# A post-norm attention and mixture-of-experts kernel: VectorE without epsilon sums, queue counts and one comparison, and with the copy of the transposed x1 that ScalarE made

## The chip, the cores and the metric

The kernel runs on one core of a Trainium2 chip. The metric is the device time of one execution in microseconds (us). The core has TensorE (PE in the profile, with its weight loads shown apart as PEld), VectorE (DVE), ScalarE (ACT), GpSimd (POOL) and SyncE (SP), each with its own instruction stream; they wait for each other through semaphores.

## The reference, cut to what matters

Each of the 32 x 256 tokens (128 features) is normalised, projected to q, k and v, and attends in two windows of three neighbours with 16 heads. The result passes a projection, a second norm and a GELU layer, and is added to the input and normalised to x1. A gate then picks two of eight experts for each token; their output and that of a shared expert are added, and the sum is normalised.

```python
def layer_norm(x, g, b, eps=1e-06):
    m = x.mean(-1, keepdims=True)
    v = ((x - m) ** 2).mean(-1, keepdims=True)
    return (x - m) / jnp.sqrt(v + eps) * g + b
...
x = layer_norm(input_feature, g1, b1)
q = x @ Wq + bq
k = x @ Wk + bk
v = x @ Wv + bv
out_f = local_attn(windows(q, False), windows(k, False), windows(v, False))[:, :, 1, :]
out_r = local_attn(windows(q, True), windows(k, True), windows(v, True))[:, :, 1, :]
out = jnp.concatenate([out_f, out_r], axis=2) @ Wfb + bfb
out = layer_norm(out + x, g2, b2)
return jax.nn.gelu(out @ Wo + bo, approximate=False)
...
logits = xt @ gate_w.T
scores = jax.nn.softmax(logits.astype(jnp.float32), axis=1).astype(x.dtype)
top_scores, sel = jax.lax.top_k(scores, TOP_K)
...
for e in range(NUM_EXPERTS):
    m = (eid == e)[:, None]
    xe = jnp.where(m, routed_in, 0.0)
    h = jax.nn.silu(xe @ w1[e]) * (xe @ w3[e])
    out_routed = out_routed + jnp.where(m, h @ w2[e], 0.0)
```

Each of the two parts (attention, experts) is called once, as `x = _layernorm(x + part(x))`, with an epsilon of 1e-05.

## The kernel before

There are two parts. The first (some 0 to 284 us) makes x1 and sorts the tokens into queues in DRAM, one queue for each of the 28 pairs of experts (`PAIRS`). The second (284 to 533 us) takes 92 blocks of 128 queued tokens through their experts. The change lies in the first part and in the short plan between the two.

**The first part is one software pipeline of 25 turns** (t = 0 to 24) over 17 groups of 4 x 128 tokens. Each engine runs its own `body(t, r)` once for each turn, in the order in which the code stands, and in one turn it works on several groups of different age: `xin` statistics of group t, q, k and v of t-1, attention scores of t-2, the weighted values of t-3, the second norm of t-4, GELU of t-5, and the gate of t-7 and t-8. On VectorE, ScalarE, TensorE and GpSimd turns 9 to 16 are a loop of four turns that runs twice; the turns before and behind it are written out. No scheduler stands behind this: the order on an engine is that of the code, and semaphores (`s_...`, counted by `done`, `hub`) tie the engines together.

The names that the change touches, in the order of a turn:

- `variances` (L737): the means and variances of up to three norms go to `ln_mv` (kind 0: input, 1: second norm, 2: x1). VectorE then adds the epsilons of all three in one instruction: `ln_ve` (L741).
- `inverse_roots` on ScalarE: a logarithm `ln_log` (L903), an exponential `ln_rs` (L907). VectorE makes `ln_nb` (L760) of it, and with both ScalarE writes the normalised tiles `xh` (L926), `x1g` (L936) and `yh` (L976).
- `x1T` (L962): TensorE transposes x1 into the PSUM bank `ps_t0` (L1110), ScalarE copies it to SBUF, and TensorE multiplies it with the gate's weights (L1135) into `ps_logit`, which lies in the bank `ps_s`.
- The gate on VectorE: `top` and `top8i` (the highest logits and their places), `bit` and `code` (the pair as a number), two `below` comparisons (L619, L620), `hot` (L625: one where the token's pair is), then `csum` (L630) and `carry` (L635), which count each pair's tokens so far, and `score`, `larger` and x1's last columns (L651 to L662).
- The places on TensorE in the next turn: six matmuls into `ps_pos` (L1081 and L1040), of `hot`, of `base` and of `carry`; VectorE reads them as `hpos` (L667) and `slot` (L674), by which GpSimd scatters the rows (L470).
- GpSimd also weights the values (`pv`, L481) and adds the residual (`r`, L493).

After the last turn one matmul of `carry` gives the counts of all queues; from them VectorE works out `pad_at` and the plan of the blocks.

Of the kernel before, what the change touches and what calls it, by code (L numbers as in the profile page):

```python
# [67 lines left out]
def constants():  # L68
# [41 lines left out]
def build(nc, a, test=None):  # L110
    with ExitStack() as ctx:
# [70 lines left out]
        ln_ve = sb("ln_ve", [P, 2, 3, G])  # L182
# [13 lines left out]
        hot = sb("hot", [P, G, PAIRS], BF16)  # L196
# [3 lines left out]
        csum = sb("csum", [P, PAIRS])  # L200
        carry = sb("carry", [P, 2, PAIRS], BF16)
# [11 lines left out]
        ps_logit = ps_s_flat[:, 0:G * E].rearrange("p (g e) -> p g e", g=G)  # L213
        ps_pos = ps_s_flat[:, G * E:G * E + G * PAIRS].rearrange("p (g j) -> p g j", g=G)
# [10 lines left out]
        s_obn, s_bn, s_agg, s_ve, s_log, s_rs, s_nb = (sem("s_" + n) for n in ("obn", "bn", "agg", "ve", "log", "rs", "nb"))  # L225
# [12 lines left out]
        s_csum, s_carry, s_pos, s_hpos, s_slot = (sem("s_" + n) for n in ("csum", "carry", "pos", "hpos", "slot"))  # L238
# [17 lines left out]
        n_j = sb("n_j", [P, PAIRS])  # L256
# [101 lines left out]
        TABLE, PLAN = 2, 13  # L358
# [87 lines left out]
        def _(pool):  # L446
# [6 lines left out]
            pool.memset(carry[:, 0], 0.0).then_inc(s_init, 1)  # L453
# [63 lines left out]
        def _(dve):  # L517
# [24 lines left out]
            dve.wait_ge(s_init, 10)  # L542
            dve.wait_ge(s_const, 4)

# [87 lines left out]
            def gate_carry(h, rh):  # L632
# [62 lines left out]
            def statistics(t, r):  # L695
# [3 lines left out]
                if isinstance(t, int) and t >= HUB:  # L699
                    gate_hot_places(t - 8)  # L700
# [10 lines left out]
                if gate:  # L711
                    gate_hot_places(t - 8)
# [13 lines left out]
            def variances(t, r, parts):  # L726
# [8 lines left out]
                for kind in parts:  # L735
                    for i in range(G):
                        ins = dve.bn_aggr(ln_mv[:, r2, kind, i], ln_st[:, kind, i])  # L737
                ins.then_inc(s_agg, 1)
                dve.wait_ge(s_agg, hub(t))
                wait(dve, s_rs, hub(t - 2) if not isinstance(t, int) or t >= 2 else 0)  # L740
                dve.tensor_tensor(ln_ve[:, r2], ln_mv[:, r2, :, :, 1], eps3.rearrange("p (k g) -> p k g", k=3),  # L741
                                  ALU.add).then_inc(s_ve, 1)

            def body(t, r):
# [20 lines left out]
                if gate:  # L765
# [6 lines left out]
                    gate_hot(h)  # L772
# [446 lines left out]
```

## Time and profile before

| what | value |
|---|---|
| time, median of 3 runs | 532.59 us (531.39 to 534.85) |
| the profiled execution: its time, its span | 534.44 us, 532.6 us |
| busy, share of the span | PE 87%, PEld 73%, DVE 69%, ACT 63%, POOL 48% |
| mean granted clock of TensorE | 0.937 of full speed |
| chain that ended last, by engine | PE 57%, DVE 16%, issue 11%, ACT 8%, POOL 3%, DMA 3% |

The shares are means over two parts with different limits. Between 100 and 202 us, in the middle of the first part, DVE, ACT and PE are each busy for over nine tenths of the time, and the chain of work that ended last runs on DVE there; in the second part it runs on PE. The change touches the first part alone, so what counts is a turn of the pipeline there.

### The profile page before, as it was taken

How to read it: one execution, taken by the hardware profiler on the slowest of the kernel's cores; microseconds unless marked ns; L12 is line 12 of the kernel's file. 1: busy time of each engine (PE TensorE's matmuls, PEld its weight loads, DVE VectorE, ACT ScalarE, POOL GpSimd, SP SyncE). 2: the span in 40 equal slices, each digit the busy share in tenths (PEclk: the TensorE clock that was granted, in tenths of full speed). 3: DMA queues.
4: the chain of work that ended last, by engine and by line, in shares of the span. 5: the costliest groups of instructions: out<-in, count | busy, mean ns of one | idle time of the engine just before them, and what ended most of it. 6: DMA issues, size and time to landing. Idle time of an engine off the chain costs nothing.

```text
span 532.6 us, 12482 instructions
## 1 busy us (share of the span) xinstructions
PE 465.4 (87%) x3010; PEld 389.3 (73%) x3011; DVE 367.7 (69%) x1704; ACT 336.5 (63%) x874; POOL 255.1 (48%) x262
## 2 busy tenths in 40 slices
PE   3678999999989999787658999999999999999940
PEld 0455777878878888575534988998998998999940
DVE  4476687999979998944361666766767667667650
ACT  0445499999989999766421655655565656565620
POOL 1022344466665666663561055455454454554552
PEclk9998999999998999877559999999999999999985
DMA  6321011122211111000013223212121121111000
GB/s 213 113 67 39 22 39 41 46 73 87 68 49 48 46 45 48 27 20 22 27 51 98 62 79 86 50 49 64 41 53 53 41 56 52 47 53 49 14 1 1
DMA packets 27913, 28.51 MB, mean 54 GB/s; under 512 B 5402, under 2 KB 21542, under 8 KB 27738
## 3 DMA queue, kind: packets, MB, share of 16 engines
q1 hardware_dynamic: 21866, 18.96, 12.6%
q0 software_dynamic: 4992, 8.54, 4.8%
q10 hardware_dynamic: 1008, 0.47, 0.3%
q8 instruction: 17, 0.28, 0.2%
q14 instruction: 30, 0.25, 0.2%
HBM read 17.47 MB, written 12.31 MB: 56 GB/s over the span
## 4 chain that ended last, share of the span: by engine, by line
PE 57%; DVE 16%; issue 11%; ACT 8%; POOL 3%; DMA 3%; SPq 0%; DVEq 0%; POOLq 0%; ACTq 0%
PE ps_kv L1174 8%; PE ps_kv L1175 7%; PE ps_z L1196 6%; PE ps_s L1190 4%; PE ps_s L1188 4%; PE ps_q L1176 4%; PE ps_s L1189 4%; PE ps_y L1176 4%; PE ps_y L1040 4%; DVE ln_st L692 4%; DVE sc L568 3%; PE ps_kv L1126 2%; PE ps_t L1181 2%; DMA x_both<-in_L_attn_input_feature 2%; DVE ln_mv L737 2%
## 5 line engine op out<-in xcount | busy, mean ns | idle before, releaser
L510 POOL DMA_INDIRECT out<-xs x92 | 91.6, 995 | 77.0 <-DVE xs L871 55.5
L481 POOL TENSOR_TENSOR pv<-kv,prob 128x512 f32<-128x512 f32 x51 | 53.9, 1083 | 92.1 <-DVE prob L687 92.1
L1009 ACT ACTIVATE xsT<-ps_t 128x128 f32<-128x128 f32 x92 | 25.5, 277 | 97.7 <-PE ps_t L1181 97.7
L470 POOL DMA_INDIRECT queue_dram<-x1g,slot x64 | 62.8, 981 | 21.8 <-issue 16.7
L845 DVE TENSOR_TENSOR xs<-xs,ps_s 128x128 f32<-128x128 f32 x92 | 26.5, 288 | 63.5 <-PE ps_s L1190 61.2
L1174 PE MATMUL ps_kv<-wall,xsT 128*128 128x256 f32 x184 | 55.9, 386 | 1.5 <-ACT xsT L1009 0.9
L1175 PE MATMUL ps_kv<-wall,xsT 128*128 x184 | 54.8, 379 | 0.0
L1022 ACT ACTIVATE hidT<-ps_z 128x384 f32<-128x384 f32 x92 | 45.1, 490 | 5.0 <-PE ps_z L1196 1.6
L505 POOL TENSOR_TENSOR o_rs<-o_ve,minus_half 128x4 f32<-128x4 f32 x23 | 24.0, 1042 | 49.6 <-DVE o_ve L865 49.6
L1196 PE MATMUL ps_z<-packed,hid 128*128 128x128 f32 x276 | 45.2, 273 | 0.0
L1175 PEld LDWEIGHTS ps_kv<-wall,xsT 128*128 128x128 f32 x184 | 34.9, 190 | 4.8
L1040 PE MATMUL ps_y<-packed,at 128*128 128x128 f32 x256 | 37.9, 309 | 0.0
L1040 PEld LDWEIGHTS ps_y<-packed,at 128*128 128x128 f32 x256 | 34.6, 218 | 4.1 <-issue 4.1
L1188 PE MATMUL ps_s<-wall,hidT 128*128 128x128 f32 x184 | 35.8, 277 | 1.2 <-ACT hidT L1022 1.2
L837 DVE TENSOR_TENSOR hid<-silu,ps_kv 128x128 f32<-128x128 f32 x92 | 26.5, 288 | 13.7 <-ACT silu L1017 10.4
L1190 PE MATMUL ps_s<-wall,hidT 128*128 x184 | 35.6, 276 | 0.0
L1189 PE MATMUL ps_s<-wall,hidT 128*128 x184 | 35.6, 275 | 0.0
L1126 PE MATMUL ps_kv<-packed,xT 128*128 128x256 f32 x136 | 34.0, 396 | 1.6 <-ACT xT L951 1.6
L1016 ACT ACTIVATE silu<-ps_kv,xs 128x128 f32<-128x128 f32 x92 | 34.2, 371 | 0.0
L1188 PEld LDWEIGHTS ps_s<-wall,hidT 128*128 128x128 f32 x184 | 27.9, 192 | 8.2 <-ACT hidT L1022 1.6
L493 POOL TENSOR_TENSOR r<-gz,x_both 128x512 f32<-128x512 f32 x16 | 20.3, 1267 | 27.6 <-ACT gz L956 27.6
L1196 PEld LDWEIGHTS ps_z<-packed,hid 128*128 128x128 f32 x276 | 33.2, 142 | 0.0
(163 smaller groups left out, 1234.9 us busy)
## 6 DMA issues: line engine op xcount, KB each, us to landing
x_both<-in_L_attn_input_feature SPq DMA_DIRECT2D x31, 256.0 KB, 2.8
xs<-queue_dram SPq DMA_DIRECT2D x92, 66.0 KB, 1.8
wall<-in_experts SPq DMA_DIRECT2D x1, 1728.0 KB, 10.9
out<-xs POOLq DMA_INDIRECT x92, 2.3
queue_dram<-pad SPq DMA_DIRECT2D x22, 66.0 KB, 1.6
queue_dram<-x1g,slot POOLq DMA_INDIRECT x64, 2.7
packed<-in_packed SPq DMA_DIRECT2D x1, 674.5 KB, 3.9
queue_dram<-pad ACTq DMA_DIRECT2D x7, 66.0 KB, 2.1
```

The costliest lines, as they stand in the source:

```text
L470: pool.indirect_dma_start(queue_dram, bass.IndirectOffsetOnAxis(ap=slot[:, rg % 2, i:i + 1], axis=0), x1g[:, rg, i], None).then_inc(s_queu ...
L481: ins = pool.tensor_tensor(pv[:, j].rearrange("p g (h d) -> p g h d", h=HEADS), kv[:, G * rg + j:G * rg + j + G, 1].rearrange("p g (h d) - ...
L510: pool.indirect_dma_start(out_rows, bass.IndirectOffsetOnAxis(ap=xs[:, k, WHERE:WHERE + 1].bitcast(U32), axis=0), xs[:, k, 0:D], None, bou ...
L1022: act.activation(hidT[:, rb % 2], ps_hT[:, 0:3], ACT.Identity).then_inc(s_hidT, 1)
L1040: return pe.matmul(out, lhsT, rhs, start=False, stop=stop, skip_group_check=True)
L1126: mm = pe.matmul(ps_kv[:, i].rearrange("p k d -> p (k d)"), xT[:, rg, i], wqkv[:, D:3 * D], start=True, stop=True, skip_group_check=True)
L1174: pe.matmul(ps_ha[q][:, 0:2], xsT[:, q], wall[:, E, 0:2], start=True, stop=True, skip_group_check=True)
L1175: pe.matmul(ps_ha[q][:, 2:4], xsT[:, q], up(ea), start=True, stop=True, skip_group_check=True)
L1188: pe.matmul(ps_o, hidT[:, q, 0], wall[:, E, 2], start=True, stop=False)
L1189: pe.matmul(ps_o, hidT[:, q, 1], down(ea), start=False, stop=False)
L1190: pe.matmul(ps_o, hidT[:, q, 2], down(eb), start=False, stop=True).then_inc(s_omm, 1)
L1196: mm = pe.transpose(ps_hT[:, k], hid[:, rb % 2, k], ident)
```

## The change

VectorE loses four instructions of a turn and gets one:

- the epsilon sum `ln_ve` goes. ScalarE takes the logarithm straight from the variances in `ln_mv`, with the epsilon as the bias; since there are two epsilons, it takes two instructions for the one;
- `csum` and `carry` go. `hot` has two buffers, and `ps_pos` is no longer begun anew in each turn: TensorE goes on adding to it, for the group before (a new matrix `rest`, ones less `tri`, and ones) and for the new group. That is eight matmuls in a turn for six;
- the two `below` comparisons become one, which reads the pair of indices in turned order;
- the copy of `x1T` out of PSUM moves from ScalarE, where it stood behind GELU and the table load that follows it, to VectorE, between `ln_mv` and `sc` (`gate_input`).

The logits move to the bank `ps_t0` that x1 was copied from, and TensorE waits for `s_topi` before it writes to that bank again. TensorE's loop holds turns 10 to 17. The queue counts come from `ps_pos` by four small matmuls, and VectorE reads them there with no copy `n_j` first.

```diff
+            def gate_input(h, rh):
+
+                apart(dve, done(h, 1))
+                dve.wait_ge(s_x1t, done(h, 1))
+                wait(dve, s_logit, done(h - 2, 1))
+                dve.tensor_copy(x1T[:, rh % 2], ps_t0[:]).then_inc(s_x1T, 1)
+
...
-                i0, i1 = top8i[:, :, 0], top8i[:, :, 1]
-                dve.tensor_tensor(below[:, :, 0], i0, i1, ALU.is_lt)
-                dve.tensor_tensor(below[:, :, 1], i1, i0, ALU.is_lt).then_inc(s_below, 1)
...
+                second = top8i[:, :, 1:2]
+                other = bass.AP(second.tensor, second.offset, [list(second.ap[0]), list(second.ap[1]), [-1, TOPK]])
+                dve.tensor_tensor(below[:], top8i[:, :, 0:TOPK], other, ALU.is_lt).then_inc(s_below, 1)
...
-            def gate_count(h):
-                dve.wait_ge(s_hot, done(h, 1))
-                dve.tensor_reduce(csum[:], hot[:].rearrange("p g j -> p j g"), AX.X, ALU.add).then_inc(s_csum, 1)
...
-                dve.wait_ge(s_csum, done(h, 1))
-                dve.tensor_tensor(carry[:, rh % 2], carry[:, 1 - rh % 2], csum[:], ALU.add).then_inc(s_carry, 1)
...
-                dve.wait_ge(s_agg, hub(t))
-                wait(dve, s_rs, hub(t - 2) if not isinstance(t, int) or t >= 2 else 0)
-                dve.tensor_tensor(ln_ve[:, r2], ln_mv[:, r2, :, :, 1], eps3.rearrange("p (k g) -> p k g", k=3),
-                                  ALU.add).then_inc(s_ve, 1)
...
+                if gate:
+                    gate_input(h, rh)
                 if soft:
                     scores(g)
...
-                act.wait_ge(s_ve, hub(t))
-                act.activation(ln_log[:], ln_ve[:, r % 2], ACT.Ln).then_inc(s_log, 1)
+                act.wait_ge(s_agg, hub(t))
+                act.activation(ln_log[:, 0:2], ln_mv[:, r % 2, 0:2, :, 1], ACT.Ln, bias=eps_attn)
+                act.activation(ln_log[:, 2], ln_mv[:, r % 2, 2, :, 1], ACT.Ln, bias=eps_out).then_inc(s_log, 1)
...
-                g, rg = t - 7, (r - 7) % RING
-                if runs(g, 1):
-                    act.wait_ge(s_x1t, done(g, 1))
-                    wait(act, s_logit, done(g - 2, 1))
-                    act.activation(x1T[:, rg % 2], ps_t0[:], ACT.Identity).then_inc(s_x1T, 1)
...
+                        pe.wait_ge(s_hpos, done(g - 1, 1))
+                        add(ps_pos, rest[:], last, False)
+                        for i in range(1, G):
+                            add(ps_pos[:, 0:i], ones[:], last[:, i:i + 1].to_broadcast([P, i, PAIRS]), False)
                     for i in range(G - 1):
-                        add(ps_pos[:, i + 1:G], ones[:], hot[:, i:i + 1].to_broadcast([P, G - 1 - i, PAIRS]), False)
-                    add(ps_pos, ones[:], base[:].unsqueeze(1).to_broadcast([P, G, PAIRS]), False)
-                    add(ps_pos, ones[:], carry[:, 1 - rg % 2].unsqueeze(1).to_broadcast([P, G, PAIRS]), True).then_inc(s_pos, 1)
+                        add(ps_pos[:, i + 1:G], ones[:], now[:, i:i + 1].to_broadcast([P, G - 1 - i, PAIRS]), False)
+                    add(ps_pos, tri[:], now, True).then_inc(s_pos, 1)
...
-                    wait(pe, s_x1T, done(t - 8, 1))
+                    wait(pe, s_topi, done(t - 8, 1))
...
+                    wait(pe, s_topi, done(g - 1, 1))
```

Where instructions stand, at three places of a turn in the loop. First VectorE, from the variances to the scores, before (a row is the line, the operation, the tile written and the tiles read, the shape, and the semaphores waited for):

```order
L737 BN_AGGR ln_mv<-ln_st 128x2 [waits s_bn,s_init]
L737 BN_AGGR ln_mv<-ln_st 128x2 x11
L741 TENSOR_TENSOR ln_ve<-ln_mv,packed 128x12 [waits s_rs,s_agg]
L568 TENSOR_REDUCE sc<-prod 128x192 [waits s_prod]
L760 SCALAR_TENSOR_TENSOR ln_nb<-ln_mv,ln_rs 128x12 [waits s_yh,s_x1,s_xh,s_rs]
L581 TENSOR_REDUCE smax<-sc 128x64 [waits s_sc]
```

The epsilon sum stands between the variances and the scores. The same place after the change:

```order
L732 BN_AGGR ln_mv<-ln_st 128x2 [waits s_bn,s_init]
L732 BN_AGGR ln_mv<-ln_st 128x2 x11
L593 COPY x1T<-ps_t 128x512 [waits s_logit,s_x1t,s_init]
L565 TENSOR_REDUCE sc<-prod 128x192 [waits s_prod]
L754 SCALAR_TENSOR_TENSOR ln_nb<-ln_mv,ln_rs 128x12 [waits s_yh,s_xh,s_x1,s_rs,s_agg]
L578 TENSOR_REDUCE smax<-sc 128x64 [waits s_sc]
```

The copy has taken its place, and it waits for TensorE's transposes of this turn (`s_x1t`), which the epsilon sum did not. Next ScalarE, from the table load behind GELU to the second norm's tile, before:

```order
L957 ACT_TABLE_LOAD
L962 ACTIVATE x1T<-ps_t 128x512 [waits s_logit,s_x1t]
L902 REGISTER_ALU
L903 ACTIVATE ln_log<-ln_ve 128x12 [waits s_ve]
L907 ACTIVATE ln_rs<-ln_log 128x12 [waits s_nb,s_log]
L970 ACTIVATE at<-ps_t,packed 128x512 [waits s_y,s_atmm]
L976 ACTIVATE yh<-ps_y,ln_nb,ln_rs 128x128 [waits s_yt,s_nb]
```

The copy of x1T stands ahead of the inverse roots, and its `s_x1t` wait as well. The same place after:

```order
L948 ACT_TABLE_LOAD
L892 REGISTER_ALU
L893 ACTIVATE ln_log<-ln_mv,packed 128x8 [waits s_agg]
L894 ACTIVATE ln_log<-ln_mv,packed 128x4
L898 ACTIVATE ln_rs<-ln_log 128x12 [waits s_nb,s_log]
L956 ACTIVATE at<-ps_t,packed 128x512 [waits s_y,s_atmm]
L962 ACTIVATE yh<-ps_y,ln_nb,ln_rs 128x128 [waits s_yt,s_nb]
```

The copy is gone and the logarithm is two. Last TensorE's places, behind the transposes of yh, before:

```order
L1074 MATMUL ps_z<-packed,yh 128x128 [waits s_gz,s_yh]
L1081 MATMUL ps_s<-hot,tri 128x112 [waits s_carry,s_hot]
L1040 MATMUL ps_s<-hot,ones 128x84
L1040 MATMUL ps_s<-hot,ones 128x56
L1040 MATMUL ps_s<-hot,ones 128x28
L1040 MATMUL ps_s<-base,ones 128x112
L1040 MATMUL ps_s<-carry,ones 128x112
L1091 MATMUL ps_t<-packed,xh 128x128 [waits s_x1T,s_xh]
```

Six matmuls in a row end with the counts in `carry`. After:

```order
L1060 MATMUL ps_z<-packed,yh 128x128 [waits s_gz,s_yh]
L1026 MATMUL ps_s<-hot,rest 128x112 [waits s_hpos,s_hot]
L1026 MATMUL ps_s<-hot,ones 128x28
L1026 MATMUL ps_s<-hot,ones 128x56
L1026 MATMUL ps_s<-hot,ones 128x84 x2
L1026 MATMUL ps_s<-hot,ones 128x56
L1026 MATMUL ps_s<-hot,ones 128x28
L1026 MATMUL ps_s<-hot,tri 128x112
L1084 MATMUL ps_t<-packed,xh 128x128 [waits s_topi,s_xh]
```

They are eight, all of `hot`, and the transposes of xh behind them wait for the reading of the logits (`s_topi`) in place of x1T.

## Rows read from the trace of the kernel before

**Rows 1.** Turns in the loop: stretch, length, each engine's busy time, clock, DMA share, GB/s.
```profile
100.42:113.36 12.94, 12.15 (x90) 10.00 (x89) 12.49 (x62) 11.95 (x25) 8.48 (x9) 1.00 0.20 63
113.36:125.90 12.54, 11.89 (x89) 10.00 (x89) 12.21 (x62) 11.97 (x25) 8.30 (x9) 1.00 0.20 65
...
153.43:166.30 12.87, 11.09 (x72) 9.44 (x70) 11.63 (x62) 9.68 (x23) 7.20 (x7) 0.87 0.17 53
...
178.58:190.74 12.16, 11.98 (x89) 10.06 (x89) 11.92 (x63) 11.75 (x25) 8.23 (x9) 1.00 0.14 44
```

**Rows 2.** Timeline of one turn (start, length), and one ln_ve of turn 9.
```profile
179.38 1.74 DVE L562 TENSOR_TENSOR prod<-ps_q,kv 128x1536 f32<-128x1536 f32 x1
...
180.07 0.60 PE L1110 MATMUL ps_t<-packed,x1g 128*128 128x128 f32 x4
...
181.36 1.27 POOL L493 TENSOR_TENSOR r<-gz,x_both 128x512 f32<-128x512 f32 x1 [0.81 <-ACT gz L956]
181.96 0.69 DVE L741 TENSOR_TENSOR ln_ve<-ln_mv,packed 128x12 f32<-128x12 f32 x1
182.58 1.74 DVE L568 TENSOR_REDUCE sc<-prod 128x192 f32<-128x1536 f32 x1
...
L741 DVE TENSOR_TENSOR ln_ve<-ln_mv,packed x1: 1149/1149/1149, 103.8 to 103.8; 128x12 f32<-128x12 f32 x1
```

**Rows 3.** Timeline of the same turn, the gate's part on VectorE.
```profile
186.29 0.16 DVE L619 TENSOR_TENSOR below<-top8i 128x4 f32<-128x4 uint32 x1
186.37 0.16 DVE L620 TENSOR_TENSOR below<-top8i 128x4 f32<-128x4 uint32 x1
...
188.09 0.31 DVE L630 TENSOR_REDUCE csum<-hot 128x28 f32<-128x112 bf16 x1
188.32 0.54 DVE L682 RECIPROCAL rden<-den 128x64 f32<-128x64 f32 x1
...
188.80 0.17 DVE L635 TENSOR_TENSOR carry<-carry,csum 128x28 bf16<-128x28 bf16 x1
188.92 0.17 DVE L658 TENSOR_TENSOR larger<-below,score 128x8 f32<-128x8 f32 x1
```

**Rows 4.** Timeline, a copy-sized VectorE instruction of turn 18.
```profile
216.03 0.73 DVE L549 SCALAR_TENSOR_TENSOR kv<-kv_bias,packed,kv 128x512 f32<-128x512 f32 x1
```

**Rows 5.** Timeline of the same turn as rows 2, ScalarE.
```profile
182.59 0.60 ACT L962 ACTIVATE x1T<-ps_t 128x512 f32<-128x512 f32 x1
...
183.09 0.20 ACT L903 ACTIVATE ln_log<-ln_ve 128x12 f32<-128x12 f32 x1
...
184.43 1.50 ACT L976 ACTIVATE yh<-ps_y,ln_nb,ln_rs 128x128 f32<-128x128 f32 x4 [0.32 <-DVE ln_nb L760]
```

**Rows 6.** Timeline of TensorE, from one product with yT to the next.
```profile
178.76 0.39 PE L1033 MATMUL ps_z<-bias,ones 3*128 3x512 bf16 x1 [0.36 <-ACT yT L945]
...
189.64 0.21 PE L1040 MATMUL ps_s<-base,ones 128*128 128x112 bf16 x1
...
189.68 0.21 PE L1040 MATMUL ps_s<-carry,ones 128*128 128x112 bf16 x1
...
191.00 0.38 PE L1033 MATMUL ps_z<-bias,ones 3*128 3x512 bf16 x1 [0.22 <-ACT yT L945]
```

**Rows 7.** Timeline of VectorE where the loop's second pass begins.
```profile
152.05 0.87 DVE L692 BATCH_NORM_STATS2 ln_st<-x_both 128x6 f32<-128x128 f32 x4 [2.79 <-issue]
```

**Rows 8.** Timeline of the turns behind the loop, 18 to 22.
```profile
219.13 0.17 DVE L741 TENSOR_TENSOR ln_ve<-ln_mv,packed 128x12 f32<-128x12 f32 x1
...
247.78 1.06 PE L1135 MATMUL ps_s<-packed,x1T 128*128 128x8 f32 x8 [2.16 <-ACT x1T L962]
...
255.02 1.06 PE L1110 MATMUL ps_t<-packed,x1g 128*128 128x128 f32 x4
...
257.17 0.60 ACT L962 ACTIVATE x1T<-ps_t 128x512 f32<-128x512 f32 x1
...
263.92 0.60 ACT L962 ACTIVATE x1T<-ps_t 128x512 f32<-128x512 f32 x1 [1.20 <-PE ps_t L1110]
```

More of the change, by code:

```diff
@@ L138, in build @@
         ones = sb("ones", [P, P], BF16)
+        rest = sb("rest", [P, P], BF16)
         base = sb("base", [P, PAIRS], BF16)
@@ L199, in build @@
         larger = sb("larger", [P, G, TOPK])
-        csum = sb("csum", [P, PAIRS])
-        carry = sb("carry", [P, 2, PAIRS], BF16)
         hpos = sb("hpos", [P, G, PAIRS])
@@ L212, in build @@
         ps_s_flat = ps_s_bank[:].rearrange("p g d -> p (g d)")
-        ps_logit = ps_s_flat[:, 0:G * E].rearrange("p (g e) -> p g e", g=G)
-        ps_pos = ps_s_flat[:, G * E:G * E + G * PAIRS].rearrange("p (g j) -> p g j", g=G)
+        ps_logit = ps_t0[:, 0, 0:G * E].rearrange("p (g e) -> p g e", g=G)
+        ps_pos = ps_s_flat[:, 0:G * PAIRS].rearrange("p (g j) -> p g j", g=G)
         s_w, s_bias, s_kvb = sem("s_w"), sem("s_bias"), sem("s_kvb")
@@ L223, in build @@
         s_xres = sems("s_xres", RING)
-        s_obn, s_bn, s_agg, s_ve, s_log, s_rs, s_nb = (sem("s_" + n) for n in ("obn", "bn", "agg", "ve", "log", "rs", "nb"))
+        s_obn, s_bn, s_agg, s_log, s_rs, s_nb = (sem("s_" + n) for n in ("obn", "bn", "agg", "log", "rs", "nb"))
         s_xh, s_xt, s_xT = sem("s_xh"), sem("s_xt"), sem("s_xT")
@@ L237, in build @@
         s_bit, s_code, s_below, s_larger = (sem("s_" + n) for n in ("bit", "code", "below", "larger"))
-        s_csum, s_carry, s_pos, s_hpos, s_slot = (sem("s_" + n) for n in ("csum", "carry", "pos", "hpos", "slot"))
+        s_pos, s_hpos, s_slot = (sem("s_" + n) for n in ("pos", "hpos", "slot"))
         s_meta = sem("s_meta")
@@ L541, in _ @@
             dve.tensor_copy(base[:], kst[:, K_BASE:K_BASE + PAIRS]).then_inc(s_const, 1)
-            dve.wait_ge(s_init, 10)
+            dve.wait_ge(s_init, 9)
             dve.wait_ge(s_const, 4)
+            dve.tensor_tensor(rest[:], ones[:], tri[:], ALU.subtract).then_inc(s_const, 1)
             def edge(g):
@@ L663, in gate_meta, with gate_hot_places @@
                                   ALU.max).then_inc(s_meta, 1)
-            def gate_hot_places(h):
+            def gate_hot_places(h, rh):
                 dve.wait_ge(s_pos, done(h, 1))
-                dve.tensor_tensor(hpos[:], hot[:], ps_pos, ALU.mult).then_inc(s_hpos, 1)
+                dve.tensor_tensor(hpos[:], hot[:, rh % 2], ps_pos, ALU.mult).then_inc(s_hpos, 1)
             def gate_slots(h, rh):
@@ L798, in _ @@
             dve.wait_ge(s_count, 1)
[L799 to L800 removed]
             with nc.allow_low_precision(reason="whole numbers below 2 ** 24"):
[L802 to L803 removed]
+                dve.tensor_copy(pad_at[:], ps_pos[:, 0]).then_inc(s_tab, 1)
+                dve.tensor_tensor(nblk_u[:, 0], ps_pos[:, 0], kst[:, K_FIRST:K_FIRST + PAIRS], ALU.subtract).then_inc(s_plan, 1)
                 dve.wait_ge(s_plan, 1)
@@ L1079, in body @@
                     pe.wait_ge(s_hot, done(g, 1))
-                    wait(pe, s_carry, done(g - 1, 1))
-                    pe.matmul(ps_pos, tri[:], hot[:], start=True, stop=False, skip_group_check=True)
+                    now, last = hot[:, rg % 2], hot[:, 1 - rg % 2]
+                    if isinstance(g, int) and g == 1:
+                        pe.matmul(ps_pos, ones[:], base[:].unsqueeze(1).to_broadcast([P, G, PAIRS]),
+                                  start=True, stop=False, skip_group_check=True)
+                    else:
+                        pe.wait_ge(s_hpos, done(g - 1, 1))
+                        add(ps_pos, rest[:], last, False)
+                        for i in range(1, G):
+                            add(ps_pos[:, 0:i], ones[:], last[:, i:i + 1].to_broadcast([P, i, PAIRS]), False)
                     for i in range(G - 1):
-                        add(ps_pos[:, i + 1:G], ones[:], hot[:, i:i + 1].to_broadcast([P, G - 1 - i, PAIRS]), False)
-                    add(ps_pos, ones[:], base[:].unsqueeze(1).to_broadcast([P, G, PAIRS]), False)
-                    add(ps_pos, ones[:], carry[:, 1 - rg % 2].unsqueeze(1).to_broadcast([P, G, PAIRS]), True).then_inc(s_pos, 1)
+                        add(ps_pos[:, i + 1:G], ones[:], now[:, i:i + 1].to_broadcast([P, G - 1 - i, PAIRS]), False)
+                    add(ps_pos, tri[:], now, True).then_inc(s_pos, 1)
                 g, rg = t - 1, (r - 1) % RING
@@ L1132, in body @@
                     pe.wait_ge(s_x1T, done(g, 1))
-                    wait(pe, s_hpos, done(g - 1, 1))
                     for i in range(G):
@@ L1146, in body @@
                     keep_warm(6)
-            pipeline(pe, body, NG + 8)
-            pe.wait_ge(s_carry, NG - 1)
+            pipeline(pe, body, NG + 8, 2 * RING + 2)
             pe.wait_ge(s_hpos, NG - 1)
-            pe.matmul(ps_s_flat[:, 0:PAIRS], ones[:], carry[:, (NG - 1) % 2], start=True, stop=True).then_inc(s_count, 1)
+            add(ps_pos[:, 0], rest[:], hot[:, (NG - 1) % 2, 0], False)
+            for i in range(1, G):
+                mm = add(ps_pos[:, 0], ones[:], hot[:, (NG - 1) % 2, i], i == G - 1)
+            mm.then_inc(s_count, 1)
             keep_warm(7, ps_q)
```

37 lines of the change are left out of this document (14 added, 23 removed).

## The prediction

> **What bounds the kernel now.** I read the busy time turn by turn first, because the shares of the page are means over two different parts. In the loop's turns VectorE, ScalarE and TensorE are all busy for some 11.7 to 12 of 12.16 us [rows 1]. A change that relieves one of three such engines gives the distance to the second. So I asked the timeline what each of them waits for.
>
> VectorE waits for nothing in a settled turn, but one of its instructions is longer than it should be. `ln_ve` adds twelve numbers per partition. In turn 18 it takes 0.17 us [rows 8], in the settled turn 0.69 us, and in turn 9 it takes 1.149 us [rows 2]. In the settled turn it ends at 182.65, where GpSimd's `r`, which started at 181.36 for 1.27 us, ends as well (182.63) [rows 2]. So I read `ln_ve` as held until GpSimd's tensor instruction is through. Other instructions are not: `prod`, which reads one operand from PSUM, takes 1.74 us beside GpSimd's weighting, and the reduction `sc` takes the same 1.74 us [rows 2].
>
> The Trainium skill has this in "SBUF — State Buffer", where it lists the two sides of the memory: VectorE and GpSimd have one pair of ports in common, locked for a whole instruction, and VectorE wants it with two SBUF inputs. By that rule the trace agrees, and the new copy, whose one input is in PSUM, would not be held.
>
> ScalarE waits 0.32 us in the settled turn, for `ln_nb` [rows 5]. TensorE waits 0.22 us, for yT, between the product at 178.76 and that at 191.00 [rows 6]. Its own work in a turn is therefore 12.24 - 0.22 = 12.02 us.
>
> **The change part by part.** VectorE first, in start-to-start times of the settled turn, since instructions overlap by a little.
>
> - `ln_ve` gives back 182.58 - 181.96 = 0.62 us [rows 2].
> - One `below` gives 0.08 us, the distance of the two starts [rows 3].
> - `csum` gives 188.32 - 188.09 = 0.23 us [rows 3].
> - `carry` gives between 0 and 0.12 us (188.92 - 188.80) [rows 3]. I take 0: it lies in the time in which `larger` waits for the score.
> - The copy of 128 x 512 costs between 0.58 us (a third of `prod`: 1.74 x 512 / 1536) [rows 2] and 0.73 us (an instruction of that size, with three operands) [rows 4]. I take 0.65 us long and 0.60 to the next start, by the one that also reads PSUM.
>
> The sum is 0.60 - 0.62 - 0.08 - 0.23 = -0.33 us. VectorE's turn would be 11.83 us.
>
> The Trainium skill speaks against the move itself: "Perfetto Trace Analysis", in its part on Scalar and DVE operations, offloads work from a saturated VectorE to ScalarE, and this change goes the other way. By its overheads (about 125 ns for VectorE on PSUM, 51 ns for ScalarE) the copy would start its successor about 0.07 us later than on ScalarE, after 0.57 us, and the sum would be -0.36 us, an estimate from that page; no run so far shows such a copy on VectorE.
>
> ScalarE loses the copy, 183.09 - 182.59 = 0.50 us, and gains a second logarithm. That costs between 0.10 us (half of the 0.20 us that the one takes) and 0.38 us (a quarter of the four `yh`, which also read a bias and a scale from SBUF) [rows 5]. I take 0.25 us. Its turn is 12.16 - 0.32 - 0.50 + 0.25 = 11.6 us.
>
> TensorE gains two matmuls. The last two of `ps_pos` start 0.04 us apart [rows 6]; I take 0.09 us for the two. Its turn is 12.02 + 0.09 = 12.1 us. New waits do not delay it: `s_topi` is raised before `s_hot`, for which TensorE waited earlier in the turn anyway.
>
> So VectorE's relief is mostly cut off by TensorE. A settled turn goes from 12.16 to 12.1 us. **The loop:** turn 9 goes from 12.94 to 12.1 us, turn 10 from 12.54 to 12.1 [rows 1]: -0.84 and -0.44. Four settled turns give -0.05 each, -0.2. Turns 12 and 13 I leave as they are. Between them VectorE stands for 2.79 us with nothing that the profile shows [rows 7], and turn 13 takes 12.87 us with a granted clock of 0.87 [rows 1]; the change touches no cause of that. The loop gives -1.5 us.
>
> **The wait that comes in.** The copy waits for the transposes of x1, and behind it on VectorE stand `sc`, `ln_nb` and the whole gate. In the settled turn the transposes end at 180.67, 1.3 us before the copy's place [rows 2]. In turn 8, the first with a gate, it is about even. I cost it at nothing in the loop; without that cover it costs as much as TensorE is late.
>
> **The turns behind the loop.** In turn 18 `ln_ve` is not held (0.17 us [rows 8], 0.09 to the next start), so the copy in its place delays `sc` and `ln_nb` by 0.60 - 0.09 = +0.5 us, and TensorE waits for that chain. In turns 19 and 20 the chain goes through ScalarE: GELU, table load, x1T, inverse roots. Without x1T, with the second logarithm, each gives -0.25 us. So far that is 0. In turn 20 TensorE also stands 2.16 us for x1T at the logits [rows 8], which wait for the table load; after the change they come first, and the gate's exponential on ScalarE no longer comes late: -0.3 us. In turn 21 the transposes end at 255.02 + 1.06 = 256.08, but x1T starts at 257.17, behind the table load [rows 8]: -1.0 us more. From turn 22 on x1T waits for the transposes (1.20 us [rows 8]), so either engine would start at the same time; the copy is 0.05 us longer in two turns: +0.1. At the end `csum` leaves the path to the last slots: -0.2 us. Sum: -1.4 us.
>
> **The rest.** In turns 0 to 7, which have no x1T, ScalarE pays for the second logarithm, and the epsilon sum's 0.09 us leaves the path: 0 within 0.5 us. `rest` is made in VectorE's first wait for data. The plan lies beside the last scatters. The second part is unchanged.
>
> In all -1.5 - 1.4 = -2.9 us. The profiled execution is 534.44 us with a span of 532.6; the same loss leaves 531.5 there. Against the median of 532.59, which I forecast, it leaves **529.7 us**.
>
> **The rivals.** *TensorE is no floor.* Its matmuls' ends are modelled, and some of what I count as its work may be waiting in disguise. Then VectorE's 11.83 us set the turn: -1.1 and -0.7 us in turns 9 and 10, six others at -0.33, -2.0; with -1.4 behind the loop -5.2 us, **527.4 us**. If the stall at 152 us were absorbed by an engine that is ahead, another 1 us would go. For it: VectorE waits for nothing in those turns. Against it: TensorE's 12.0 us come out of two successive turns.
>
> *The gain is given back.* The loop's turns settle where they are, by TensorE or by the copy waiting for transposes that come later once VectorE is ahead, and only the drain's -1.4 us stays, less 0.5 in the first turns where ScalarE has two logarithms: about **531.7 us**. For it: slack of a few tenths on every engine.
>
> *The copy is held like the sum it replaces.* If GpSimd's `r` holds the copy too, it starts in the settled turn at 181.96, waits until 182.63 and takes 0.60 us behind that: 0.65 us more than I counted. VectorE's turn becomes 11.83 + 0.65 = 12.5 us, +0.3 in six turns, and turns 9 and 10 gain nothing: +1.9 us. Behind the loop `r` runs in the copy's place in turns 19 to 21, so that gain goes and turn 18's +0.5 stays: +2.4 us, **535.0 us**, slower. It decides as soon as a copy that starts beside `r` ends more than 0.7 us later. Against it: `prod` and `sc` are not held [rows 2].
>
> **How the numbers follow.** Chances: the forecast 0.47, TensorE no floor 0.25, given back 0.16, the copy held 0.12. The second logarithm (0.15 us in some ten turns on ScalarE's chain) and the copy (0.1 us) move each by about 1 us, and three runs of this kernel lie 3.5 us apart. The range reaches from 526.0 us, beyond the second case, to 534.4 us, just below the last: about 2 in 10 are outside. A measurement of this kernel tells about 1% (5.3 us) from no change. Below 527.3 us lies nearly half of the second case and little of the first: 0.19. Above 537.9 us lies the tail of the last: 0.05. Within 1%: 0.76.
>
> **What would show it.** Right: no VectorE instruction in that place that ends with `r`; a copy of 0.6 to 0.7 us; turns 9 to 11 of about 12.1 us, all alike; ScalarE waiting about 0.5 us for `ln_nb`; TensorE waiting less than 0.15 us for yT; in turn 21 the copy right behind the transposes. Wrong: turns under 12 us (no floor), copies above 1 us (held), or idle time on VectorE ahead of the copy. Another stretch of low granted clock, of which turn 13 shows one, would break the sum from outside it.

## The result, and the profile after

The changed kernel takes **524.73 us** (median of four runs, 523.72 to 525.06), the kernel before 532.66 us beside it. The ratio is 0.9844, with a 95% interval of 0.9808 to 0.9879. It is faster, by 6 to 10 us; 529.7 us were forecast, and the time lies below the range. The profiled execution takes 524.44 us with a span of 522.6 us, 10.0 us less than that of before.

Lines of the page after: the busy time of TensorE, the clock that it was granted in the 40 slices, and the two queues that bring instructions (packets, MB, share).

```profile
PE 458.9 (88%) x3042; PEld 384.7 (74%) x3043; DVE 365.2 (70%) x1649; ACT 335.1 (64%) x881; POOL 255.0 (49%) x261
PEclk9998999999999999797569999999999999999985
q8 instruction: 17, 0.28, 0.2%
q14 instruction: 24, 0.20, 0.1%
```

The clock and the second of these queues before, to compare:

```profile
PEclk9998999999998999877559999999999999999985
q14 instruction: 30, 0.25, 0.2%
```

The windows of the same turns as in [rows 1], here from one `prod` to the next, so turns 9, 10, 13 and 15:

```profile
101.44:113.81 12.37, 12.37 (x96) 10.61 (x96) 11.74 (x59) 12.14 (x26) 8.44 (x9) 1.00 0.21 66
113.81:125.78 11.97, 11.81 (x91) 9.79 (x90) 11.64 (x60) 11.35 (x24) 8.46 (x9) 1.00 0.20 68
150.09:162.13 12.04, 11.92 (x92) 10.12 (x93) 11.70 (x59) 11.64 (x25) 8.01 (x8) 1.00 0.18 53
174.10:185.97 11.87, 11.81 (x92) 10.02 (x92) 11.62 (x59) 11.54 (x25) 8.24 (x9) 1.00 0.14 45
```

Turn 13 has its full clock now, and a settled turn takes 11.87 to 11.97 us instead of 12.16. VectorE's timeline answers to [rows 2] and [rows 7]:

```profile
147.92 0.68 DVE L687 BATCH_NORM_STATS2 ln_st<-x_both 128x6 f32<-128x128 f32 x3 [0.30 <-issue]
...
164.60 0.66 DVE L593 COPY x1T<-ps_t 128x512 f32<-128x512 f32 x1
165.17 1.74 DVE L565 TENSOR_REDUCE sc<-prod 128x192 f32<-128x1536 f32 x1
```

and GpSimd's beside it:

```profile
164.41 1.27 POOL L489 TENSOR_TENSOR r<-gz,x_both 128x512 f32<-128x512 f32 x1 [1.12 <-ACT gz L947]
```

The stall of 2.79 us [rows 7] has become 0.30. The copy runs while `r` runs (164.41 to 165.68) and is not held: 0.66 us long, 0.57 to the next start.

Behind the loop the logits of x1 on TensorE answer to [rows 8]:

```profile
214.69 1.06 PE L1128 MATMUL ps_t<-packed,x1T 128*128 128x8 f32 x8 [1.91 <-DVE x1T L593]
...
227.88 0.96 PE L1128 MATMUL ps_t<-packed,x1T 128*128 128x8 f32 x8
...
237.96 1.06 PE L1128 MATMUL ps_t<-packed,x1T 128*128 128x8 f32 x8 [0.78 <-DVE x1T L593]
```

Where the 10.0 us of the two spans went, from starts of `prod` and of the logits: up to the products of turn 8 (87.70 before, 88.14 after) +0.44; from there to the products of turn 17 (203.48, 197.95) 115.78 becomes 109.81, -5.97; from there to the last logits (271.32, 260.93) 67.84 becomes 62.98, -4.86; the rest +0.40. Of the loop's -5.97, turn 12 has -2.91 (15.34 to 12.43) and turn 13 -0.88 (12.92 to 12.04), where I had forecast nothing. These are differences of two executions; the timed runs give the whole as -6.4 to -10.2 us.

### The profile page after: what moved, and what is told of

Read it like the earlier page. It is cut to its first block, busy times and chain, and to the rows that moved or that the text cites. A ratio compares the mean times of both kernels' runs of the same rounds, so it can differ in the third digit from the quotient of the medians.

```text
span 522.6 us, 12465 instructions
## 1 busy us (share of the span) xinstructions
PE 458.9 (88%) x3042; PEld 384.7 (74%) x3043; DVE 365.2 (70%) x1649; ACT 335.1 (64%) x881; POOL 255.0 (49%) x261
## 4 chain that ended last, share of the span: by engine, by line
PE 53%; ACT 19%; DVE 9%; issue 9%; POOL 4%; DMA 3%; SPq 1%; POOLq 0%; ACTq 0%; DVEq 0%
PE ps_kv L1169 8%; PE ps_kv L1170 7%; PE ps_z L1191 6%; PE ps_s L1185 4%; PE ps_s L1184 4%; PE ps_s L1183 4%; PE ps_q L1171 4%; PE ps_y L1171 4%; ACT xh L917 3%; DVE sc L565 3%; ACT x1g L927 3%; ACT yh L962 3%; POOL pv L477 2%; PE ps_kv L1120 2%; PE ps_t L1176 2%
## 5 line engine op out<-in xcount | busy, mean ns | idle before, releaser
L1026 PE MATMUL ps_y<-packed,at 128*128 128x128 f32 x256 | 34.2, 289 | 0.0
L1026 PEld LDWEIGHTS ps_y<-packed,at 128*128 128x128 f32 x256 | 31.1, 199 | 3.8 <-issue 3.8
```

Source lines behind the costliest of these rows:

```text
L1026: return pe.matmul(out, lhsT, rhs, start=False, stop=stop, skip_group_check=True)
```

## The experiments

All times in us. "Loop" is from the products of turn 8 to those of turn 17, "drain" from there to the last logits, with its granted clock, all from the profiled execution; median, and ratio to the kernel before with its 95% interval, from the timed runs.

| kernel | median | ratio | loop | drain | clock |
|---|---|---|---|---|---|
| before | 532.66 | 1 | 115.78 | 67.84 | 0.74 |
| after | 524.73 | 0.9844 (0.9808-0.9879) | 109.81 | 62.98 | 0.81 |
| b_shift | 530.59 | 0.9981 (0.9948-1.0014) | 113.24 | 67.05 | 0.77 |
| b_128 | one run, 534.91 | | 114.87 | 64.54 | 0.79 |
| a_shift | 528.91 | 0.9935 (0.9894-0.9976) | 114.55 | 65.26 | 0.76 |
| bs_ve | 527.01 | 0.9909 (0.9871-0.9948) | 110.83 | 65.71 | 0.79 |
| bs_copy | 531.31 | 0.9994 (0.9960-1.0028) | 116.60 | 62.89 | 0.81 |
| queue | 529.20 | 0.9932 (0.9899-0.9964) | 112.04 | 67.75 | 0.77 |
| ve_copy | 524.31 | 0.9849 (0.9787-0.9911) | 110.23 | 61.77 | 0.83 |
| a_act | 527.46 | 0.9912 (0.9878-0.9945) | 110.86 | 65.68 | 0.77 |
| a_less | 525.25 | 0.9868 (0.9816-0.9921) | 109.75 | 67.22 | 0.75 |
| b_warm | 529.22 | 0.9941 (0.9909-0.9974) | 115.74 | 62.22 | 0.82 |
| a_warm | 521.81 | 0.9817 (0.9747-0.9886) | 109.81 | 60.96 | 0.85 |
| a_best | 521.28 | 0.9783 (0.9719-0.9847) | 109.74 | 59.71 | 0.92 |

### The stall at the loop's back edge

VectorE's loop holds four turns and runs twice; the stall lies where it goes back. In the stall of before (149.26 to 152.05) one packet arrives on a queue that brings instructions. The packets of 149.2 to 152.1 us of before, with GB/s in 40 slices:

```profile
GB/s 0 0 0 0 0 0 0 0 0 0 0 113 0 0 0 0 0 0 0 0 0 0 0 0 0 0 0 0 0 0 0 0 0 0 0 0 0 0 0 0
...
q14 instruction: 1, 0.01, 0.8%
```

From 125 to 193 us this queue has 6 packets before and 2 after. The kernels below agree: over a whole execution the four with the stall (before, a_shift, b_128, b_warm) have 30 or 31 packets on this queue, the ten without it 24 or 25. The change takes instructions out: counted in the two programs, VectorE's loop has 307 instructions before and 296 after, and stands behind 264 others before and 252 after. So the cause could be the length or the place.

**b_shift**, **b_128** and **a_shift** move the loop and leave it as it is. The waits are met already; two become one instruction.

```diff
 b_shift, VectorE (b_128: 60 and 196; a_shift, in the changed kernel: 48 and 0)
             dve.wait_ge(s_const, 4)
+            for _ in range(60):
+                dve.wait_ge(s_const, 4)
...
+                if isinstance(t, int) and t == 2:
+                    for _ in range(60):
+                        dve.wait_ge(s_const, 4)
                 if soft:
                     products(g, rg)
```

> The kernel before with 60 waits that are already met, put on VectorE ahead of its loop, in two places where it waits for data and for q anyway; 60 instructions more there, the loop itself as it was (307 instructions). Theory 'place': VectorE's 2.79 us at 152 us are a wait for instructions at the loop's back edge, in which instruction packets land (one in 150.0 to 150.2 us); whether the first instructions of the loop are still held depends on where the loop begins. Then the stall goes (under 0.5 us), turn 13 keeps its full clock, and the time is 532.6 - 2.5 - 0.9 = about 529 us. Rival 'length': the stall comes from the number of instructions in the loop (307 before, 296 after) or from the work in it; then it stays at 2.8 us and the time is 532.6 us.

> The changed kernel with 24 instructions (waits that are already met) on VectorE ahead of its loop; the loop itself is that of the changed kernel (296 instructions). Theory 'place': the loop now begins 24 instructions later, its first instructions are gone at the back edge, and a stall of 2 to 3 us is back between turns 12 and 13, with a slower turn 13 behind it: 524.7 + 2.5 to 3.5 = 527 to 528.5 us. Rival 'length': no stall, 524.7 us.

> The kernel before with 128 instructions (waits that are already met) on VectorE ahead of its loop, where 60 took the stall away; a packet of instructions in the trace has 8,192 bytes, as many as 128 instructions of 64 bytes. Theory 'place in blocks of 256': the loop then begins 128 instructions later than in the kernel before, half a block on, and all of it is held: no stall at the back edge (0.3 us), about 529 us. Rival 'place in blocks of 128': the loop stands in its blocks just as in the kernel before, and the stall of 2.8 us is there. Rival 'length': 2.8 us too, but that has been measured against. The 98 waits ahead of the first products may delay the start by up to 2 us.

VectorE's first instruction behind the back edge, in the three kernels:

```profile
148.37 0.87 DVE L694 BATCH_NORM_STATS2 ln_st<-x_both 128x6 f32<-128x128 f32 x4 [0.29 <-issue]
```

```profile
150.36 0.87 DVE L689 BATCH_NORM_STATS2 ln_st<-x_both 128x6 f32<-128x128 f32 x4 [2.81 <-issue]
```

```profile
155.84 0.87 DVE L694 BATCH_NORM_STATS2 ln_st<-x_both 128x6 f32<-128x128 f32 x4 [2.77 <-issue]
```

60 instructions take the stall away (b_shift), 24 bring it back in the changed kernel (a_shift), and 128 put the kernel before where it was (b_128). Length is out: 307 instructions without the stall, 296 with it. So the place decides. That 128 more give the stall again and 60 do not fits a place that counts in blocks of 128 instructions; three places are few to fix the size of a block. A packet of q14 (0.20 MB by 24, on the page after) is about 8 KB.

The Trainium skill, "Runtime: NRT & Kernel Launch", in "Instruction fetch mechanics", says that a taken branch to an instruction outside the blocks held has to wait for a fetch; by that rule the trace agrees. It gives the blocks as 16 KiB, 256 instructions; b_128, half such a block on with the stall unchanged, speaks for 128 on VectorE.

In the traces the place is worth 2.54 us in the loop (b_shift against before) and 4.74 us in the changed kernel (a_shift against after). Part of that is the clock of turn 13, behind the stall: its granted clock is 0.87 in before and 0.76 in a_shift. In b_128, where it stays at 1.00, the loop is 1.63 us longer than in b_shift. The timed runs give -0.2% (-0.5 to +0.1, so -2.8 to +0.5 us) for b_shift, where 529 us were expected and 530.59 measured, and +0.9% for a_shift, as the difference of two ratios. The first is less than the trace says, but doesn't exclude it.

### VectorE, ScalarE and TensorE in a settled turn

The next kernels do parts alone. Those on the kernel before have waits as in b_shift (bs_ve and ve_copy 140 in all, which are 70 instructions, the others 120; the expectations count the instructions), and none has the stall.

**bs_ve**: no `ln_ve`, two logarithms; x1T and the queue as before.

```diff
-                dve.tensor_tensor(ln_ve[:, r2], ln_mv[:, r2, :, :, 1], ..., ALU.add).then_inc(s_ve, 1)
...
-                act.activation(ln_log[:], ln_ve[:, r % 2], ACT.Ln).then_inc(s_log, 1)
+                act.activation(ln_log[:, 0:2], ln_mv[:, r % 2, 0:2, :, 1], ACT.Ln, bias=eps3[:, 0:1])
+                act.activation(ln_log[:, 2], ln_mv[:, r % 2, 2, :, 1], ACT.Ln, bias=eps3[:, 2 * G:2 * G + 1]).then_inc(s_log, 1)
```

> One part of the change alone: the kernel before without the epsilon sum ln_ve, with the two logarithms that take epsilon as a bias; x1T stays on ScalarE, the queue sums stay. (70 waits that are already met stand on VectorE ahead of its loop, so that its loop begins where the back edge doesn't stall; to be compared with 530.6 us of the kernel before with 60 of them.) Theory 'ScalarE next': VectorE's settled turn falls from 12.16 by 0.62 to 11.54 us, but ScalarE, which keeps x1T and gains 0.25 us, has 12.16 - 0.32 + 0.25 = 12.1 us; settled turns of 12.1 us, only turns 9 and 10 gain, 529 to 530 us. Rival 'VectorE alone': settled turns fall to TensorE's 11.9 us, 527 to 528.5 us.

Settled turns take 12.08 us (from one `ln_nb` to the next, 168.67, 180.75 and 192.83). ScalarE shows no wait from 105 to 195 us, and VectorE stands ahead of `ln_nb` until ScalarE's `ln_rs` has ended (180.66), although the profile puts the wait down to "issue":

```profile
180.45 0.21 ACT L910 ACTIVATE ln_rs<-ln_log 128x12 f32<-128x12 f32 x1
...
180.75 0.17 DVE L762 SCALAR_TENSOR_TENSOR ln_nb<-ln_mv,ln_rs 128x12 f32<-128x12 f32 x1 [0.52 <-issue]
```

ScalarE is the bound, as the first theory said. But the time, 527.01 us, lies below that theory's range, and the loop gains 2.41 us on b_shift, more than turns 9 and 10 (12.28 and 12.24 us) give: turns 12 to 14, which in b_shift took 12.87, 12.41 and 12.55 us, take 12.75, 11.85 and 12.08. In those three turns of b_shift the held sum takes 0.79, 0.81 and 0.99 us, against 0.69 in the settled turn behind them. So without the stall too it costs more where VectorE has come out of step.

**bs_copy**: the copy alone.

```diff
-                    act.activation(x1T[:, rg % 2], ps_t0[:], ACT.Identity).then_inc(s_x1T, 1)
...
+                dve.tensor_copy(x1T[:, rh % 2], ps_t0[:]).then_inc(s_x1T, 1)
```

> The other part alone: the kernel before with the copy of x1T on VectorE, with the epsilon sum and the queue sums kept (60 waits that are already met ahead of VectorE's loop, as in the kernel it is to be compared with, 530.6 us). Theory 'VectorE bound': the settled turn grows by the copy's 0.6 us, from 12.16 to about 12.75 us; 8 such turns are +5 us, the drain gains 1 to 1.5; about 534 us. Rival 'absorbed': ln_ve is held until GpSimd's r ends, ScalarE ends earlier, and the copy takes the place of time that VectorE spends held: settled turns of 12.2 us or less, 529 to 530 us.

```profile
153.75:166.78 13.03, 12.07 (x91) 9.86 (x90) 12.70 (x64) 11.31 (x23) 8.01 (x8) 1.00 0.16 51
166.78:179.82 13.04, 12.26 (x92) 10.03 (x92) 12.71 (x64) 11.37 (x25) 8.29 (x9) 1.00 0.15 51
```

VectorE is the bound, as in the first theory, and the turn is 0.3 us longer than its sum. The loop loses 3.4 us on b_shift, the drain is shorter by 4.2, at a higher clock: no change in all (531.31 us), where 534 were expected.

**queue**: the queue sums and the one comparison alone (the changed kernel with the lines of bs_ve and bs_copy turned back).

> The queue sums and the one comparison alone: the changed kernel with the copy of x1T back on ScalarE and with the epsilon sum back on VectorE (60 waits that are already met ahead of VectorE's loop, so that its back edge doesn't stall; to be compared with 530.6 us of the kernel before with 60 of them). Theory 'VectorE's sum': without csum and one comparison VectorE's settled turn falls from 12.18 by 0.31 to 11.87 us, ScalarE then has 11.84, TensorE 11.9: turns of 11.9 us, -2 us in the loop, 528 to 528.5 us. Rival 'held longer': what VectorE gains it stands longer in ln_ve, which ends with GpSimd's r (0.69 us becomes 1.0 us): turns of 12.1 to 12.2 us, 530 us.

VectorE's sum and GpSimd's `r` beside it, in settled turns of b_shift and of this kernel (each with VectorE's row first):

```profile
178.11 0.69 DVE L743 TENSOR_TENSOR ln_ve<-ln_mv,packed 128x12 f32<-128x12 f32 x1
```

```profile
177.51 1.27 POOL L493 TENSOR_TENSOR r<-gz,x_both 128x512 f32<-128x512 f32 x1 [0.81 <-ACT gz L961]
```

```profile
178.58 0.88 DVE L732 TENSOR_TENSOR ln_ve<-ln_mv,packed 128x12 f32<-128x12 f32 x1
```

```profile
178.16 1.27 POOL L490 TENSOR_TENSOR r<-gz,x_both 128x512 f32<-128x512 f32 x1 [0.99 <-ACT gz L946]
```

In both the sum ends with `r`, within 0.03 us (178.80 and 178.78; 179.46 and 179.43). VectorE came earlier and stood longer: the settled turn is 12.17 us, as in b_shift (12.19). The rival had the mechanism; the time, 529.20 us, lies between the two forecasts. The loop's -1.2 us come from turns 8 to 11.

**ve_copy**: bs_ve with the copy; the queue sums stay.

> Without the epsilon sum and with the copy of x1T on VectorE, but with the queue sums csum and carry and both comparisons kept (70 waits that are already met ahead of VectorE's loop). Theory 'VectorE bound': VectorE's settled turn is that of the changed kernel, 11.94 us, and 0.31 us more: 12.25 us; 8 turns are +2.5 us against the changed kernel, about 527 us. Rival: the sums stand beside other waits, turns stay at 11.95 to 12.0 us, 525 us.

```profile
162.82:174.90 12.08, 12.00 (x91) 10.11 (x91) 11.79 (x63) 11.66 (x25) 8.31 (x9) 1.00 0.17 56
174.90:186.88 11.98, 11.92 (x90) 9.96 (x89) 11.77 (x62) 11.53 (x24) 8.25 (x9) 1.00 0.14 44
```

12.0 us instead of 12.25: my theory fell, and the rival's 525 us were near (524.31). The queue sums and the second comparison are worth 0.1 us in a turn here, 0.42 us in the loop, and nothing that the timed runs can tell. One reason shows in the timelines: from the start of `gdif` to that of `hot` it is 0.55 us in both kernels (181.46 to 182.01 here, 180.68 to 181.23 in the changed kernel), with two comparisons or one.

**a_act**: the changed kernel with the copy back on ScalarE (the lines of bs_copy turned back).

> The changed kernel with the copy of x1T back on ScalarE, ahead of its inverse roots; the epsilon sum, the queue sums and the comparison stay changed. Theory 'ScalarE next': ScalarE's turn is 11.6 + 0.5 = 12.1 us and sets the settled turn (11.95 us in the changed kernel), +1 us in the loop; behind the loop x1T is late again behind the table load, the logits wait for it and TensorE's clock falls there: +1.5 to +4; in all 527 to 530 us. Rival: ScalarE has slack, the move of the copy is worth nothing, 524.7 us.

Turns take 12.06 and 11.98 us, ScalarE shows no wait in them, the loop is 1.05 us longer, and TensorE waits 0.85 and 2.16 us for the logits of turns 19 and 20, as before the change: 527.46 us, as expected.

**a_less**: the two products of ones ahead of z are left out in the loop's turns.

```diff
-                    keep_warm(2, ps_t1)
+                    if isinstance(t, int):
+                        keep_warm(2, ps_t1)
                     pe.wait_ge(s_yT, done(g, 1))
```

> The changed kernel without the two products of ones ahead of z on TensorE in the turns of the loop (0.43 us start to start; behind and ahead of the loop they stay). Theory 'TensorE is the floor of a settled turn at 11.97 us': without them its turn is 11.54 us, and the turn falls to what VectorE has, about 11.8 us: -0.1 to -0.2 in each of 8 turns, 523 to 524 us. Rival 'VectorE or a chain sets it': turns stay at 11.9 to 12.0 us, TensorE waits 0.43 us longer for yT, 524.7 us; the clock may fall where it waits.

TensorE's z in the changed kernel, and in this one:

```profile
161.65 0.39 PE L1019 MATMUL ps_z<-bias,ones 3*128 3x512 bf16 x1
...
173.62 0.39 PE L1019 MATMUL ps_z<-bias,ones 3*128 3x512 bf16 x1
```

```profile
160.22 0.39 PE L1019 MATMUL ps_z<-bias,ones 3*128 3x512 bf16 x1 [0.55 <-ACT yT L936]
...
172.18 0.39 PE L1019 MATMUL ps_z<-bias,ones 3*128 3x512 bf16 x1 [0.47 <-ACT yT L936]
```

The turn is 11.96 us with 0.47 us of waiting in it, and 11.97 without any. TensorE is not the floor, and the time stays (525.25 us), as in the rival. VectorE shows no wait in turns 13 to 15 of either kernel (one of 0.7 us in turn 16), so I take it to set the turn; no run here takes work from VectorE alone in the changed kernel.

### The clock behind the loop

**b_warm** and **a_warm** fill TensorE's waits in turns 18 to 20 with products of ones.

```diff
 ahead of y: {19: 5, 20: 2} in both; ahead of the logits: {19: 3} in b_warm, {18: 6} in a_warm
+                    more = {19: 5, 20: 2}.get(t if isinstance(t, int) else 0, 0)
+                    if more:
+                        pe.wait_ge(s_kv, NG)
+                        keep_warm(more, ps_kv[:, 0:2].rearrange("p g k d -> p (g k) d"))
```

> The kernel before with extra products of ones on TensorE where it stands idle behind the loop: 5 ahead of y in turn 19 (2.13 us idle), 2 ahead of y in turn 20 (0.79 us idle), 3 ahead of the logits in turn 19 (0.85 us idle). They go to a bank that is no longer used. Theory 'clock': in the drain it is the granted clock that decides, y at half clock takes 3.78 us and at full clock 2.05; both y come to 2.05 us and their chain is shorter by up to 2.4 us each, so 532.6 - 4 = about 528.5 us. Rival 'chain': the drain is set by the chain over ScalarE and VectorE, y's end is not what is waited for, and the time changes by less than 1 us.

> The changed kernel with extra products of ones on TensorE where it stands idle behind the loop: 6 ahead of the logits in turn 18 (1.91 us idle), 5 ahead of y in turn 19 (2.32 us idle), 2 ahead of y in turn 20 (0.79 us idle). Theory 'clock': y in turn 19, 3.42 us at low clock, comes to 2.05 us, so 524.7 - 2 = about 522.7 us, and behind the loop this kernel and the kernel before with such products differ by under 2 us instead of 5. Rival 'chain': under 1 us of change, and the 5 us stay.

The products of y in turns 19 and 20, in before, after, b_warm and a_warm:

```profile
224.74 3.78 PE L1040 MATMUL ps_y<-packed,at 128*128 128x128 f32 x16
...
238.20 3.78 PE L1040 MATMUL ps_y<-packed,at 128*128 128x128 f32 x16
```

```profile
220.10 3.42 PE L1026 MATMUL ps_y<-packed,at 128*128 128x128 f32 x16
...
231.91 2.05 PE L1026 MATMUL ps_y<-packed,at 128*128 128x128 f32 x16
```

```profile
223.37 2.05 PE L1040 MATMUL ps_y<-packed,at 128*128 128x128 f32 x16
...
234.02 2.05 PE L1040 MATMUL ps_y<-packed,at 128*128 128x128 f32 x16
```

```profile
220.28 2.05 PE L1026 MATMUL ps_y<-packed,at 128*128 128x128 f32 x16
...
230.73 2.05 PE L1026 MATMUL ps_y<-packed,at 128*128 128x128 f32 x16
```

The timed runs agree with the theory: 529.22 us (528.5 expected) and 521.81 (522.7 expected), though the ratios of a_warm and of the changed kernel overlap. With both y at full clock (2.4 GHz) the two drains are 62.22 and 60.96 us, 1.3 us apart, not 4.9; their granted clocks, 0.82 and 0.85, still differ a little. Most of the rest goes with the clock, and that differs between executions of the same drain: 62.98 and 65.26 us in after and a_shift (and 67.22 in a_less, which there lacks only the two products in turn 17), 64.54, 67.05 and 67.84 in b_128, b_shift and before. The means, 65.15 and 66.48, are 1.3 us apart again. But over all eleven drains without extra products, the five with the copy on VectorE have a mean of 64.0 us and the six with it on ScalarE 66.4, so that the change is worth some 1.3 to 2.4 us there.

**a_best** also fills the waits of turns 20 to 24: ahead of the logits {20: 2, 21: 1, 22: 1, 23: 1}, of yh {21: 4}, of hot {22: 3, 23: 3, 24: 3}.

> The changed kernel with products of ones in all the larger waits of TensorE behind the loop: those of turns 18 to 20 as in the run that gave 521.8 us, and 4 ahead of yh in turn 21 (2.25 us idle), 3 ahead of hot in turns 22 to 24 (1.9 to 2.4 us idle), 1 or 2 ahead of the logits of turns 20 to 23 (0.78 us idle). Theory 'clock': the matmuls of turns 20 to 24, which ran at half clock, take up to 0.9 us less where they lie on the chain (z 2.08 us at low clock, 1.16 at full): 2 us less, about 520 us. Rival: the chain there is VectorE's and ScalarE's, and the products come in the way of the matmuls that are waited for: 522 us or more.

The drain is 59.71 us at a clock of 0.92, and the median 521.28 us, 3.4 us below the changed kernel; a_warm has 521.81. That lies between the two forecasts, and 0.5 us from a_warm decide nothing between them. The intervals of the ratios of a_best and of the changed kernel overlap by 0.004, so that it beats the kernel before is sure, that it beats the changed kernel likely.

## Why the prediction was wrong, point by point

**The step that failed: "Turns 12 and 13 I leave as they are ... the change touches no cause of that."** It does. The instructions that it takes out ahead of VectorE's loop move the loop's place in the program, the wait for instructions at the back edge goes, and 2.79 us become 0.30. b_shift, a_shift and b_128 show that the place decides. With turn 13's clock it is 2.5 us of the loop's 5.97, where the forecast was nothing.

**"VectorE's relief is mostly cut off by TensorE."** Wrong too. TensorE's turn was to be 12.1 us; in a_less it has 11.95 - 0.47 = 11.48 without the two products of ones, some 11.9 with their 0.43 us. The prediction took 12.02 us before the change from one distance of two products, 12.24 us with a wait of 0.22. "TensorE's 12.0 us come out of two successive turns" is not so: the distance ahead of it is 12.23 us with a wait of 0.36 [rows 6], which leaves 11.87, and it begins here:

```profile
166.53 0.39 PE L1033 MATMUL ps_z<-bias,ones 3*128 3x512 bf16 x1
```

The rival *TensorE is no floor* had the mechanism: its loop gains 3.8 us, and the measured one has 5.97 - 2.54 = 3.43 us besides the place. VectorE's own sum, 11.83 us, was nearly right, though its parts were not (below): settled turns take 11.87 to 11.98.

**The parts of the sum.** The copy was to be 0.65 us long and 0.60 to the next start: 0.66 and 0.57. The estimate from the Trainium skill's overheads in "Perfetto Trace Analysis", in its part on Scalar and DVE operations, had been 0.57. What the Trainium skill says there, that offloading from a saturated VectorE to ScalarE may make sense, would not have helped at this step: with the copy on ScalarE that engine sets the turn at 12.06 us (a_act). `ln_ve` was the term with a gain behind it (bs_ve 2.41 us in the loop), `csum` and one `below` were mis-sized: -0.31 forecast, -0.1 measured (ve_copy). The second logarithm starts 0.20 us behind the first (177.66 and 177.46); 0.25 was forecast. In the order before, b_shift, bs_ve, ve_copy, after the loop's 5.97 us are: place 2.54, `ln_ve` 2.41, copy 0.60, queue 0.42. Another order gives other shares: on b_shift alone the copy costs 3.4 us (bs_copy) and the queue gives 1.2 (queue).

**Turns 9 and 10** were forecast at 12.1 each and took 12.37 and 11.97.

**The copy's wait** cost nothing in the loop, as forecast, but for 0.31 us in turn 8; the rival in which `r` holds the copy is refuted by the rows above.

**The turns behind the loop** were forecast at -1.4 us and are -1.3 where y runs at full clock in both kernels, up to -2.4 by the means. That the profile shows -4.86 goes with the clock that the two executions were granted (0.74 and 0.81). The parts of that sum were not tested one by one, so that the two numbers lie close may be luck.

**What stays open.** With -1.3 us for the drain the parts give 0.44 - 5.97 - 1.3 + 0.40 = -6.4 us, the edge of what was measured (-6.4 to -10.2). b_warm and a_warm are 7.4 us apart in the medians of the timed runs, and 7.2 by their loops and drains. Whether the clock behind the loop is higher on average with the change (no wait for x1T in turn 19) or only was in these executions, one profile of each kernel doesn't settle. The timed runs lean to the first: TensorE's granted clock over the whole kernel has a mean of 0.943 in the changed kernel (4 runs), 0.937 in the kernel before (62 runs, those beside all the kernels here) and 0.939 in b_shift (10 runs), where single runs differ by about 0.005. The place's worth in the timed runs of b_shift is less than in the trace; that too is not settled.

## What to carry to other kernels

An idle stretch that ends "issue" at a loop's back edge, with an instruction packet in it, can depend on where the loop begins: an edit that adds or removes instructions ahead of it may bring or take such a stall (2.5 us here), so try a few dozen instructions of padding before crediting the edit. An engine without idle time is not yet a floor; take work out of it and see whether the turn follows. An instruction that is held until another engine's ends swallows what is saved ahead of it, so remove the held one first.

## What the hardware showed that was not expected

- VectorE's back edge costs 0.29 to 0.30 us in the good places and 2.77 to 2.81 in the bad ones, with nothing between, for loops of 296 and 307 instructions; 128 instructions of padding give the bad place again (one execution).
- A wait that is already met costs up to 0.09 us an instruction on VectorE: 98 of them fill the 8.77 us ahead of turn 2's `kv` in b_128. In b_shift 30 stand there and the wait is for TensorE instead (5.11 us), so that theirs is hidden.

```profile
27.39 0.75 DVE L551 SCALAR_TENSOR_TENSOR kv<-kv_bias,packed,kv 128x512 f32<-128x512 f32 x1 [8.77 <-issue]
```

- An execution's drain moves by 3.3 us for the same instructions, and longer drains go with a lower granted clock: 64.54 us at 0.79 in b_128, 67.84 at 0.74 in before.
